# Decoder block with routed experts on one core: two sums moved from VectorE to GpSimd, six buffers for row ends, last expert loaded in three parts

**Trace summary.** How to read it: one execution, slowest core, us unless ns; L and a number is a source line. 1 busy time by engine, 2 the same in 40 slices (tenths; PEclk the granted TensorE clock), 3 DMA queues, 4 the chain that set the end, 5 groups by cost and what they waited for, 6 DMA issues and landing times.

```text
span 691.4 us, 12766 instructions
## 1 busy us (share of the span) xinstructions
PE 591.4 (86%) x3815; PEld 457.1 (66%) x3816; DVE 420.0 (61%) x821; ACT 379.4 (55%) x646; POOL 181.5 (26%) x257
## 2 busy tenths in 40 slices
PE   1599789999999998999897989698898889898971
PEld 1477568788888887888686768355455545554641
DVE  3453876889888887787996977234444433344430
ACT  5687978877898886876947453132232222222220
POOL 3212433032703234012231004012222222222222
PEclk9999889999999999999999799899999999999995
DMA  6999523271362623386499795846566666645653
GB/s 219 403 397 349 216 72 91 61 183 46 92 189 91 201 97 113 89 302 201 140 303 394 200 318 182 177 83 92 92 102 102 98 104 103 103 77 102 104 88 42
DMA packets 125471, 110.91 MB, mean 160 GB/s; under 512 B 95472, under 2 KB 108656, under 8 KB 125040
## 3 DMA queue, kind: packets, MB, share of 16 engines
q1 hardware_dynamic: 118272, 100.85, 50.7%
q0 software_dynamic: 7152, 9.44, 8.4%
HBM read 45.19 MB, written 45.09 MB: 131 GB/s over the span
## 4 chain that ended last, share of the span: by engine, by line
PE 49%; DMA 25%; issue 9%; DVE 7%; ACT 6%; SPq 1%; POOL 1%; POOLq 1%; DVEq 0%; ACTq 0%
DMA out<-m_y,m_to 21%; PE psum L1197 14%; PE psum L1102 12%; PE psum L1095 12%; PE psum L1223 6%; DVE m_y L1020 2%; PE psum L1089 2%; DMA xs<-xrow 2%; DMA m_x<-rows 1%; DVE m_to L1001 1%; PE psum L1231 1%; SPq L253 1%; DVE m_sum L999 1%; PE psum L1233 1%; PE psum L1232 1%
## 5 line engine op out<-in xcount | busy, mean ns | idle before, releaser
L1197 PE MATMUL psum<-xs,Ws 128*128 128x256 f16 x960 | 117.3, 280 | 4.6 <-ACT g_sg L629 2.1
L466 POOL DMA_INDIRECT out<-m_y,m_to x39 | 60.6, 1555 | 198.7 <-DVE m_y L1020 191.9
L1231 PE MATMUL psum<-W,m_x 128*128 x234 | 82.8, 354 | 33.3 <-issue 16.8
L1197 PEld LDWEIGHTS psum<-xs,Ws 128*128 128x128 f16 x960 | 95.8, 100 | 21.5 <-issue 2.9
L1233 PE MATMUL psum<-W,m_x 128*128 x234 | 82.4, 352 | 0.0
L1232 PE MATMUL psum<-W,m_x 128*128 x234 | 82.3, 352 | 0.0
L1231 PEld LDWEIGHTS psum<-W,m_x 128*128 128x128 f16 x234 | 23.2, 99 | 68.4 <-issue 52.7
L655 ACT ACTIVATE m_sg<-psum 128x512 f32<-128x512 f32 x39 | 23.3, 597 | 73.5 <-PE psum L1233 73.5
L999 DVE TENSOR_TENSOR m_sum<-m_ends 128x2 f32<-128x2 f32 x39 | 6.3, 160 | 93.9 <-DMA out<-m_y,m_to 93.9
L1095 PE MATMUL psum<-c_mk_,aw_c 128*128 128x256 f32 x256 | 60.4, 381 | 2.0 <-DVE g_h L977 1.2
L1231 PE MATMUL psum<-W,m_hT 128*128 x195 | 54.3, 279 | 7.5 <-DMA m_hT<-m_parts 7.5
(11 more groups left out here) (213 smaller groups left out, 1220.9 us busy)
## 6 DMA issues: line engine op xcount, KB each, us to landing
raw<-expert_w SPq DMA_DIRECT2D x40, 480.0 KB, 4.2
rows<-zeros SPq DMA_DIRECT2D x32, 544.0 KB, 11.7
pairs<-pair SPq DMA_DIRECT2D x32, 480.0 KB, 4.9
W<-pairs SPq DMA_DIRECT2D x8, 1920.0 KB, 9.7
xin<-x SPq DMA_DIRECT2D x8, 256.0 KB, 3.5
xres<-x SPq DMA_DIRECT2D x8, 256.0 KB, 4.4
ctxin<-ctx SPq DMA_DIRECT2D x8, 256.0 KB, 4.2
out<-x SPq DMA_DIRECT2D x8, 256.0 KB, 4.1
```

What stands on the lines that cost most here:

```text
L466: g.indirect_dma_start(out=out, out_offset=bass.IndirectOffsetOnAxis(ap=M["to"][third][:], axis=0), in_=M["y"][third][:], in_offset=None, ...
L1197: last = pe.matmul(ps[:, m * TOK:(m + 1) * TOK], Ws[:, s, part, at:at + P], x_part[c], start=(c == 0 and part == 0 and x_part is high), st ...
L1231: pe.matmul(ps, x_of(0, c), w_of(0, c), start=(c == 0), stop=False)
```

**Old kernel.**

| what | before |
|---|---|
| time, median of 3 runs (range) | 691.91 us (690.4 to 694.44) |
| the profiled execution: its own time, its span | 693.17 us, 691.4 us |
| TensorE busy | 591.4 us (86%) |
| VectorE busy | 420.0 us (61%) |
| ScalarE busy | 379.4 us (55%) |
| GpSimd busy | 181.5 us (26%) |
| the chain that ended last | TensorE 49%, DMA 25% (21% are `out<-m_y,m_to`), issue 9%, VectorE 7% |

**Reference program.**

```python
def _L0_attn_ref(x, ...):                    # RWKV-like block, 256 channels, hidden size 1024
    h = _layer_norm(x, ln1_g, ln1_b); hh = _time_shift(h)
    k, v, r = [(h * m + hh * (1 - m)) @ W.T for m, W in ((tm_mk, Wk), (tm_mv, Wv), (tm_mr, Wr))]
    x = x + jax.nn.sigmoid(r) * _wkv_run(k, v, tm_first, tm_decay) @ Wo.T
    h = _layer_norm(x, ln2_g, ln2_b); hh = _time_shift(h)
    kv = jax.nn.silu((h * cm_mk + hh * (1 - cm_mk)) @ Wkey.T) @ Wval.T
    return x + jax.nn.sigmoid((h * cm_mr + hh * (1 - cm_mr)) @ Wcr.T) * kv

def _L0_ffn_ref(x, w_router, wg, wu, wd, sg, su, sd):   # 8 experts, 2 per token, 2 shared, I = 640
    scores = jax.nn.sigmoid(xt @ w_router.T)
    topk_w, topk_i = jax.lax.top_k(scores, 2); topk_w = topk_w / topk_w.sum(-1, keepdims=True)
    comb = zeros((T, E)).at[arange(T)[:, None], topk_i].add(topk_w)
    expert_out = einsum('tei,ehi->teh', silu(einsum('th,eih->tei', xt, wg)) * einsum('th,eih->tei', xt, wu), wd)
    out = einsum('te,teh->th', comb, expert_out)
    return out + shared experts (sg, su, sd) on every token

def reference(x, ctx_2048, ...):
    x = x + _L0_attn_ref(_layernorm(x), ...)
    x = x + _wkv(w, u, _layernorm(x), ctx_2048)          # scan over time
    return x + _L0_ffn_ref(_layernorm(x), ...)
```

**Change tried.**

`c_xs` (sum of x and x1) and `d_low` (low part of the token rows) go from VectorE's list to GpSimd's, with the same operands. `m_ends`, `m_sum` and `m_to` get six buffers; `m_y` keeps three, and the wait for the indirect DMA that frees it stands in `take_y` now. SyncE's load of a block no longer waits for `row_ends_of` of the block two before. The weights of the eighth expert are loaded in three parts, one behind each of the loads of blocks 2 to 4. The fixed orders of the first stage on all engines, and the banks of PSUM that its products use, are replaced by others.

```diff
+        S["b_ends"] = [held.enter_context(nc.semaphore(f"b_ends{k}")) for k in range(UNROLL)]
...
-            ends=[kept(f"m_ends{k}", [P, 2, 2]) for k in range(2)], sum=[kept(f"m_sum{k}", [P, 2]) for k in range(3)],
-            to=[kept(f"m_to{k}", [P, 1], U32) for k in range(3)])
+            ends=[kept(f"m_ends{k}", [P, 2, 2]) for k in range(UNROLL)], sum=[kept(f"m_sum{k}", [P, 2]) for k in range(UNROLL)],
+            to=[kept(f"m_to{k}", [P, 1], U32) for k in range(UNROLL)])
...
+            def load_last_expert(part):
...
+                n = EXPERT_COLS // GROUPS_FROM
+                at = (E_R - 1) * EXPERT_COLS + part * n
+                sp.dma_start(W[:, E_R - 1, :, part * n:(part + 1) * n], pairs_dram[:, :, at:at + n]).then_inc(S["b_weights"][1], 16)
...
                 if not isinstance(b, int) or b >= 2:
-                    wait_apart(sp, (S["b_gu"], (b - 1) * 3), (S["b_sum"], b - 1))
+                    wait_apart(sp, (S["b_gu"], (b - 1) * 3))
+                if not isinstance(b, int) or b >= UNROLL:
+                    wait_apart(sp, (S["b_sum"], b - UNROLL + 1))
...
-            store_pair(3)(9); load_raw(2)(9); store_pair(0)(9); store_base(6); store_pair(2)(9); first_x(); load_weights(7)
-            store_base(7)
+            load_raw(3)(9); store_pair(1)(9); store_base(6); store_pair(2)(9); store_pair(3)(9); first_x(); store_base(7)
             for b in range(GROUPS_FROM):
-                load_x(b + 2, b % 2)
+                load_x(b + 2, (b + 2) % UNROLL)
+                load_last_expert(b)
                 turn_h(b, b % 2)
...
+            def c_xs(i):                       # in GpSimd's list; the same function leaves VectorE's
+                pool.wait_ge(S["t_x1"], i + 1)
+                pool.wait_ge(S["xres_in"], 16 * i + 16)
+                after(pool, S["c_x2"], i)
+                g.tensor_tensor(C["xs"][:], xres[:], x1[i % 2][:], ALU.add).then_inc(S["c_xs"], 1)
+
+            def d_low(i):
+                pool.wait_ge(S["d_high"], i + 1)
+                a = i % 2 * NS
+                g.tensor_tensor(xrow[:, a:a + NS, X_AT + H:X_AT + 2 * H], xf[:], xrow[:, a:a + NS, X_AT:X_AT + H], ALU.subtract).then_inc(S["d_low"], 1)
...
-            d_rs4(4); c_rs(7); d_rs4(5); d_rs(6); r_scatter(2); d_rs4(6); d_rs(7); d_rs4(7); r_scatter(3)
+            d_low(4); d_rs4(5); c_rs(7); d_low(5); c_xs(7); d_rs(6); d_rs(7); d_rs4(6); r_scatter(2); d_low(6); d_rs4(7); d_low(7)
+            r_scatter(3)
...
-            def row_ends_of(b, k, third):
-                n = 16 * (b // 2 + 1) if isinstance(b, int) else 8 * (b - k) + 16
-                dve.wait_ge(S["b_ends"][k], n)
-                if not isinstance(b, int) or b > 2:
-                    dve.wait_ge(S["acc_out"], (b - 2) * 16)
-                    dve.wait_ge(S["b_y"], b - 2)
-                v.tensor_tensor(M["sum"][third][:], M["ends"][k][:, 0, :], M["ends"][k][:, 1, :], ALU.add).then_inc(S["b_sum"], 1)
+            def row_ends_of(b, at6, round_of_buffers):
+                dve.wait_ge(S["b_ends"][at6], 16 * round_of_buffers + 16)
+                if not isinstance(b, int) or b >= UNROLL:
+                    dve.wait_ge(S["b_y"], b - UNROLL + 1)
+                    dve.wait_ge(S["acc_out"], (b - UNROLL + 1) * 16)
+                v.tensor_tensor(M["sum"][at6][:], M["ends"][at6][:, 0, :], M["ends"][at6][:, 1, :], ALU.add).then_inc(S["b_sum"], 1)
...
-            def take_y(b, k, third):
+            def take_y(b, at6):
+                if not isinstance(b, int) or b > 2:
+                    dve.wait_ge(S["acc_out"], (b - 2) * 16)
                 dve.wait_ge(S["b_down"], b + 1)
-                v.tensor_scalar(M["y"][third][:], pY[k], M["sum"][third][:, 0:1], None, ALU.mult).then_inc(S["b_y"], 1)
+                v.tensor_scalar(M["y"][at6 % 3][:], pY[at6 % 2], M["sum"][at6][:, 0:1], None, ALU.mult).then_inc(S["b_y"], 1)
```

More of the change, by code:

```diff
@@ L81, in build @@
         S["b_weights"] = [held.enter_context(nc.semaphore(f"b_weights{k}")) for k in range(2)]
-        for n in ("b_in", "b_ends", "b_hT", "shared_x"):
+        S["b_ends"] = [held.enter_context(nc.semaphore(f"b_ends{k}")) for k in range(UNROLL)]
+        for n in ("b_in", "b_hT", "shared_x"):
             S[n] = [held.enter_context(nc.semaphore(f"{n}{k}")) for k in range(2)]
@@ L294, in load_weights, with load_x @@
                     sp.wait_ge(S["d_x3"], ITEMS)
-                sp.dma_start(W[:, e], pairs_dram[:, :, e * EXPERT_COLS:(e + 1) * EXPERT_COLS]).then_inc(S["b_weights"][e == E_R - 1], 16)
-            def load_x(b, k):
+                sp.dma_start(W[:, e], pairs_dram[:, :, e * EXPERT_COLS:(e + 1) * EXPERT_COLS]).then_inc(S["b_weights"][0], 16)
+            def load_last_expert(part):
+                if part == 0:
+                    for j in range(PIECES):
+                        sp.wait_ge(S["pair_out"][j], 16 * E_R)
+                    sp.wait_ge(S["d_xf"], ITEMS)
+                    sp.wait_ge(S["d_x3"], ITEMS)
+                n = EXPERT_COLS // GROUPS_FROM
+                at = (E_R - 1) * EXPERT_COLS + part * n
+                sp.dma_start(W[:, E_R - 1, :, part * n:(part + 1) * n], pairs_dram[:, :, at:at + n]).then_inc(S["b_weights"][1], 16)
+            def load_x(b, at6):
+                k = at6 % 2
                 if not isinstance(b, int) or b >= 2:
-                    wait_apart(sp, (S["b_gu"], (b - 1) * 3), (S["b_sum"], b - 1))
+                    wait_apart(sp, (S["b_gu"], (b - 1) * 3))
+                if not isinstance(b, int) or b >= UNROLL:
+                    wait_apart(sp, (S["b_sum"], b - UNROLL + 1))
                 at = sp.value_load(block_rows[0:1, bass.ds(b, 1)], min_val=0, max_val=E_R * TILES - 1)
                 sp.dma_start_transpose(M["x"][k][:], rows[bass.ds(at * P, P), X_AT:X_AT + 2 * H]).then_inc(S["b_in"][k], 16)
-                sp.dma_start(M["ends"][k][:], row_ends[bass.ds(at * P, P)]).then_inc(S["b_ends"][k], 16)
+                sp.dma_start(M["ends"][at6][:], row_ends[bass.ds(at * P, P)]).then_inc(S["b_ends"][at6], 16)
             def turn_h(b, k):
@@ L332, in _ @@
[L332 to L335, removed]
@@ new lines, in _ @@
+            zero_rows(5)(2); zero_rows(7)(2); zero_rows(2)(3); zero_rows(1)(3); load_residual_x(2); zero_rows(0)(3)
+            zero_rows(4)(3); load_raw(1)(2); zero_rows(6)(3); zero_rows(3)(3); zero_rows(5)(3); zero_rows(7)(3); load_ctx(1)
+            load_x_item(4); load_raw(2)(1); load_raw(3)(2); store_pair(1)(2); load_residual_x(3); load_raw(0)(2); load_x_item(5)
+            turn_shared_x(0); load_residual_x(4); load_ctx(2); load_raw(1)(3); store_pair(3)(2); turn_shared_x(1); load_raw(2)(2)
@@ new lines, in _ @@
+            store_pair(0)(2); store_base(0); load_raw(3)(3); store_pair(1)(3); load_ctx(3); load_x_item(6); load_raw(0)(3)
+            store_pair(2)(2); load_raw(1)(4); store_pair(3)(3); load_residual_x(5); turn_shared_x(2); load_raw(2)(3)
+            store_pair(0)(3); load_x_item(7); store_base(1); load_ctx(4); load_raw(3)(4); store_pair(1)(4); load_residual_x(6)
+            load_raw(1)(5); store_pair(3)(4); turn_shared_x(3); store_base(2); load_raw(0)(4); store_pair(2)(3); load_ctx(5)
+            load_raw(2)(4); store_pair(0)(4); load_residual_x(7); load_raw(0)(5); store_pair(2)(4); load_raw(3)(5)
@@ L396, in constants, with then, rsqrt @@
                 iota(counts[:, 0, :], [[CAPACITY, E_R]])
[L398 to L403, removed]
+            steps = {}
+            def then(chain, op):
+                op.then_inc(S[chain], 1)
+                steps[chain] = steps.get(chain, 0) + 1
+            def rsqrt(mv, r, chain, ready):
+                then(chain, g.tensor_scalar(r[:, 0, :], mv[:, :, 1], EPS, 1.0, ALU.add, ALU.mult))
+                then(chain, g.tensor_scalar(r[:, 2, :], mv[:, :, 0], -1.0, 0.0, ALU.mult, ALU.add))
+                pool.wait_ge(S[chain], steps[chain])
+                then(chain, g.tensor_tensor(r[:, 1, :], r[:, 0, :], mhalf[:], ALU.pow))
+                pool.wait_ge(S[chain], steps[chain])
                 g.tensor_tensor(r[:, 2, :], r[:, 2, :], r[:, 1, :], ALU.mult).then_inc(ready, 1)
@@ L408, in t_rs @@
                 after(pool, S["t_xn"], i)
[L409 to L415, removed]
+                rsqrt(F["mv"], F["r"], "t_rs_chain", S["t_rs"])
             def t_rs2(i):
                 after(pool, S["t_hn"], i)
[L419 to L425, removed]
+                r, mv, chain = F["r"], F["mv"], "t_rs_chain"
+                then(chain, g.tensor_tensor(r[:, 3, :], r[:, 1, :], r[:, 1, :], ALU.mult))
+                pool.wait_ge(S[chain], steps[chain])
+                then(chain, g.tensor_tensor(r[:, 4, :], r[:, 3, :], mv[:, :, 1], ALU.mult))
+                pool.wait_ge(S[chain], steps[chain])
+                then(chain, g.tensor_scalar(r[:, 5, :], r[:, 4, :], EPS, 1.0, ALU.add, ALU.mult))
+                pool.wait_ge(S[chain], steps[chain])
                 g.tensor_tensor(r[:, 6, :], r[:, 5, :], mhalf[:], ALU.pow).then_inc(S["t_rs2"], 1)
```

(115 more changed lines are left out.)

182 lines of the change are left out of this document (75 added, 107 removed).

**Predicted.** The prediction took a ring of waits through VectorE, GpSimd and the indirect DMA to bound the second stage, the first being mostly TensorE: 691.9 - 27 (turns) - 3 (eighth expert's load) + 2 (first stage) = 664 us, 650 to 681 us 8 times in 10.

**Outcome.** New time over old: 0.962, so faster.

The changed kernel took 666.89 us (median of 4 runs, 664.81 to 668.4) against 693.17 us (690.4 to 694.99) for the kernel before in the same series: ratio 0.962, 95% interval 0.958 to 0.967, so 3.8% faster. The forecast was 664 us with 650 to 681 us.

What follows compares the result with a forecast made beforehand.

Steps and rivals of the forecast that it cites:

- the ring of waits in the second stage: Second stage: indirect DMA, VectorE's row sum and scaling, GpSimd's issue, next DMA set the pace, 5.81 us a turn.
- the turn of the second stage: Second stage: a turn falls to 5.2 us, 0.75 us less for some 36 blocks, 27 us less in all.
- a DMA with GpSimd's 0.79 us behind it: Second stage: GpSimd's own order, one indirect DMA after another, stays as a limit, 4.6 to 5.3 us a turn.
- TensorE's work: Second stage: TensorE's busy time of 5.09 us a block becomes an equal limit to the indirect DMAs.
- loading the eighth expert in three parts: Second stage's start: block 2's load takes 7.28 us beside the eighth expert; three parts give back about 3 us.
- 2 us lost in the first stage: First stage, mostly TensorE: 11 us of VectorE work leave, but late `d_low` and new orders count as 2 us lost.
- the low part of the token rows (`d_low`) on GpSimd, behind eight scatters: First stage: `d_low`, on the chain with 0.70 us, goes to GpSimd behind eight scatters; part of the 2 us lost.

**Why the prediction held in its sum, and where its terms were off.**

The main cause is the ring of waits in the second stage, where blocks of 128 rows go through the routed experts and an indirect DMA adds each block to the output. Before the change VectorE made the row sum of a block only when the indirect DMA of the block three before had landed, and since it works in order, its scaling of the next down product stood behind that; GpSimd could not start the next DMA earlier. Six buffers for row ends, sums and target rows, with the wait moved to the scaling that needs it, took VectorE out of the ring: with this part alone (SyncE's load of a block freed of its wait for a row sum with it) the kernel took 659.6 us, against 691.1 us before, and the turn from one indirect DMA to the next fell from 6.01 to 5.21 us. With that one wait put back into the changed kernel, six buffers and all else kept, it took 721.4 us instead of 666.9. That is more than the change had gained, mostly because the DMA itself took 4.6 us there and 3.9 us in the kernel before; why it did was not tried.

- The forecast took the turn of the second stage to fall to 5.2 us, 27 us less in all: measured 5.24 us and 29.4 us less. Its step that a DMA with GpSimd's 0.79 us behind it, and TensorE's work, would be the limits left over held: GpSimd waits for its own previous DMA in 31 of 38 turns, and TensorE is busy for 95 of 100 us. TensorE's busy time for a block came to 4.88 us, below the 5.09 us that the forecast took as its limit. Which of the two ends last changes within one execution: TensorE's products up to 590 us of the changed kernel's trace, the DMAs after that.
- The forecast expected 3 us from loading the eighth expert in three parts. Its step in the trace is borne out: the load of block 2 took 7.15 us beside the single load of that expert, and at most 3.0 us beside the parts; TensorE's wait for it fell from 4.8 to 0.5 us, while a new wait of 2.2 us came up. The gain in the whole time is not shown: with the parts alone added to the buffers, the kernel took 659.9 us instead of 659.6.
- The forecast counted 2 us lost in the first stage, an estimate for which it gave no row: it lost 7.4 us. This is the term that was mis-sized. The forecast named the low part of the token rows (`d_low`) on GpSimd, behind eight scatters, as a cause, and in the trace TensorE does wait 13 us for rows that stand behind them. But the cost isn't that one wait: with the scatters brought forward the kernel still took 667.7 us. Nor is it the moves as such: with the whole second stage of the changed kernel, the old orders and both sums on GpSimd, set behind row statistics that ScalarE waits for, it took 661.2 us (659.9 us without the moves). The two kernels of 666.9 and 661.2 us differ only in the orders of the first stage, the places of the moved sums among them, and in the banks, so most of the 7 us lies there (by the ratios to the kernel before, 0.962 against 0.955, about 5 us); which part of them was not settled. One thing that came with them is that ScalarE loads its function tables 30 times instead of 28, 1.28 us each; what that costs was not tried. An order alone can do this: the same moves in the old orders, with the sums set ahead of those statistics, took 667.1 us.

So the parts that carry nothing, the moved sums and the orders that came with them, gave back 5 to 7 us (by ratios or by times) of the 31 us that the ring had gained. That the sum came out so near the forecast is partly luck: the turns gave 2 us more than forecast and the start of the second stage 2 us more, and the first stage took 5 us more, so that the errors nearly cancelled.

**What to carry to other kernels.**

When a chain of waits repeats the same few short operations and one DMA in every turn, look for the operation in it that needs nothing of that DMA and waits only for a buffer. More buffers for it, with the wait set at the instruction that really reuses the memory, can take the whole engine out of the ring. Before adding the gain up, take the next limit from the same trace, here the engine with the most work in a turn and the order of the DMAs. And look at what stands behind an operation that is moved into another engine's list: the same two moves cost nothing measurable or 7 us by their places there.

**What the runs showed of the hardware.**

GpSimd took 1.46 us for the sum of x and x1 and 1.18 us for the low part of the token rows, where VectorE took 0.67 and 0.69 us. These are 16 instructions of together 10.9 us on VectorE, yet its busy time in the changed kernel fell only from 420.0 to 418.5 us. The shorter second stage has a share in that: with its buffers alone and no sum moved, VectorE was busy for 422.6 us. Between kernels that differ only in the moved sums, VectorE's busy time fell from 422.7 to 416.2 or 414.2 us by the places of the sums, 6.5 or 8.5 us instead of 10.9. One place where the two engines meet, in the trace of the changed kernel (GpSimd's timeline, then VectorE's):

```profile
327.22 1.17 POOL L467 TENSOR_TENSOR xrow<-xf,xrow 128x512 f16<-128x512 f32 x1
```

```profile
327.46 1.47 DVE L839 SCALAR_TENSOR_TENSOR x<-c_tc,c_xst 128x512 f32<-128x512 f32 x1
```

This operation of VectorE took 0.69 us on the mean of its eight in the kernel before. Here it started while GpSimd's instruction ran, and took 1.47 us, ending 0.54 us after GpSimd's end. The Trainium skill, page "Trainium Architecture — The Big Picture", section "What this means for kernel authors", says that on the engines' side of the on-chip memory only the port pair shared by VectorE and GpSimd contends, as an exclusive lock and not as a split of bandwidth; the trace agrees in this one place, with 1.47 against 0.69 us and most of the 0.69 us left when GpSimd ended.

What is left of the ring is GpSimd's wait for each indirect DMA before it starts the next. The Trainium skill, page "DMA: Bandwidth & Descriptors", section "Rules for kernel authors", says that an accumulating DMA reads its destination and writes it later with nothing holding the bytes in between, so that an earlier DMA that writes the same bytes has to be waited for; no run here shows it, since none went without that wait.
